# A token-mixing megakernel on one core: score units moved into an attention's opening, clearing moved, rows gathered five ahead

### What is the reference?

```
# 16-wide attention (L0a, L1b)
q, k = rope(q), rope(k)
scores = einsum('bqhd,bkhd->bhqk', q, k) * SM_SCALE        # masked causally
ctx = softmax(scores) @ v ;  out = ctx @ w_dense.T + b_dense

# routed network (L1f, L1g)
scores = sigmoid(x @ gate_w.T) + bias ; topk_w, topk_idx = top_k(scores, 4)
z = silu(x @ Wg[e].T) * (x @ Wu[e].T)                      # every token, its four experts
out = sum over its experts of weight * (z @ Wd[e].T), plus the shared expert
```

### Which lines change?

Three things. The first group's units 0 to 7 of turned scores move from the loop's first round into the opening, on PE between the last twelve fills, on ACT behind the last copies; the loop leaves them out (`FIRST_SEEN`). POOL's clearing moves behind a wait for all eight normalised rows (and, in L0a, behind two other clearings that SP waits for). And `AHEAD` becomes 5 in both routed networks. The change of `OPENING16` is one of order only: the `f` and `k` before the first `s` stand where they stood.

```diff
@@ OPENING16 "PE", last line @@
-        "f f k f k f k f f f f f f f f f f f f"
+        "f f k f k f k f f s f s f s f s f s f s f s f s f f f"
@@ OPENING16 "ACT", last line @@
-        "k k k k k k k k k k"
+        "k k k k k k k k k k s s s s s s s s"
@@
+FIRST_SEEN = sum(token == "s" for token, _ in opening16("PE"))
@@ steps16 @@
             if token == "s":
-                out.append(("S", kv, n))
+                if kv or n >= FIRST_SEEN:
+                    out.append(("S", kv, n))
@@ attention16, gpsimd @@
-                pool.memset(a.vg[:, :, :, :], 0.0).then_inc(a.vg_ready, 1)
-                ...
-                pool.memset(a.stacks[:, :, NH:NQK, 6, 0:3], 1.0).then_inc(a.slots_ready, 1)
                 def second_rest(t):
 ...
                 if first:
                     pool.memset(pad_row[:, :], 0.0).then_inc(pad_step, 1)
                     pool.memset(g.lora.bm[:, :], 0.0).then_inc(g.lora.filled, 1)
+                pool.wait_ge(ln.row_ready, NT)
+                pool.memset(a.vg[:, :, :, :], 0.0).then_inc(a.vg_ready, 1)
+                pool.wait_ge(a.vg_ready, 1)
+                pool.memset(a.vg[:, :, :, HD:HD + 1], 1.0).then_inc(a.vg_ready, 1)
+
+                pool.memset(a.stacks[:, :, :, 6:8, :], 0.0).then_inc(a.slots_ready, 1)
+                pool.memset(a.parts[:, :, :, :], 0.0).then_inc(a.slots_ready, 1)
+                pool.memset(a.zero[:, :], 0.0).then_inc(a.slots_ready, 1)
+                pool.wait_ge(a.slots_ready, 3)
+                pool.memset(a.stacks[:, :, NH:NQK, 6, 0:3], 1.0).then_inc(a.slots_ready, 1)
@@ attention16, scalar, the opening's loop @@
+                    elif token == "s":
+                        exponentials(0, n)
@@ attention16, tensor, the opening's loop @@
+                    elif token == "s":
+                        if n == 0:
+                            pe.wait_ge(a.qkv_read, 2 * NT)
+                            pe.wait_ge(a.stackT_copied, 5 * BLK)
+                        seen(0, n)
@@
-XRING, YRING, PAIRS, AHEAD, EARLY = 3, 3, 3, 4, 3
+XRING, YRING, PAIRS, AHEAD, EARLY = 3, 3, 3, 5, 3
```

### Where does the old version spend its time?

One profiled execution on the slowest core, in us unless ns is written; L12 is line 12 of the kernel. 1 busy time (PEld: TensorE's weight loads), 2 busy tenths in 40 slices (PEclk: granted clock), 3 DMA queues, 4 the chain that ended last, 5 costly groups with the idle time before them and its releaser, 6 DMA issues. The chain is left out here.

```text
span 2699.3 us, 42041 instructions
## 1 busy us (share of the span) xinstructions
PE 2518.7 (93%) x14382; PEld 1749.3 (65%) x14382; DVE 1919.5 (71%) x3640; ACT 1496.0 (55%) x2530; POOL 874.1 (32%) x818
## 2 busy tenths in 40 slices
PE   7899999989999999999999988899868999898996
PEld 5444446768888888888888875566544444465663
DVE  6888634568777777777777677677678887376775
ACT  4778822335555555555555542566447778325663
POOL 2100214255435343434435220355411001014553
PEclk9899999989999999999999998999988999899998
DMA  4000000010000000000000006888820000268888
GB/s 179 1 1 1 1 21 1 1 52 20 21 25 21 20 28 17 24 17 24 17 24 23 15 1 233 272 195 203 188 94 1 1 1 2 78 216 258 200 198 212
DMA packets 68719, 196.23 MB, mean 73 GB/s; under 512 B 8960, under 2 KB 9728, under 8 KB 63392
## 3 DMA queue, kind: packets, MB, share of 16 engines
q1 hardware_dynamic: 47456, 144.25, 15.9%
q0 software_dynamic: 21056, 49.30, 9.9%
HBM read 153.14 MB, written 40.37 MB: 72 GB/s over the span
## 5 line engine op out<-in xcount | busy, mean ns | idle before, releaser
L1510 ACT ACTIVATE L1a_ph<-single 128x512 fp32r<-128x512 f32 (+3 forms) x384 | 174.3, 489 | 182.0 <-PE single L1595 181.3
L1501 ACT ACTIVATE L1a_probs<-pair,L1a_least 128x128 f32<-128x128 f32 (+7 forms) x256 | 189.9, 744 | 73.4 <-DVE L1a_least L1646 72.3
L1652 DVE TENSOR_TENSOR L1a_pl<-single,L1a_ph 128x512 fp32r<-128x512 f32 (+3 forms) x384 | 199.5, 549 | 42.3 <-ACT L1a_ph L1510 41.7
L1668 DVE SCALAR_TENSOR_TENSOR x<-single,L1a_rinv,x 128x512 f32<-128x512 f32 x256 | 189.5, 745 | 56.1 <-PE single L1251 55.8
L1478 POOL TENSOR_TENSOR L1a_swapped<-L1a_swapped,L1a_sin 128x512 f32<-128x512 f32 x80 | 129.3, 1617 | 296.2 <-ACT L1a_swapped L1542 296.2
L1646 DVE TENSOR_REDUCE L1a_least<-pair 128x1 f32<-128x128 f32 (+7 forms) x256 | 190.7, 750 | 42.9 <-PE pair L1584 42.3
L538 ACT ACTIVATE L0a_probsT<-pair 128x896 f32<-128x896 f32 (+2 forms) x192 | 148.9, 811 | 55.9 <-PE pair L677 44.1
L538 ACT ACTIVATE L1b_probsT<-pair 128x896 f32<-128x896 f32 (+2 forms) x192 | 148.9, 811 | 54.9 <-PE pair L677 43.0
L837 DVE CUSTOM_DVE_ANT_0 single<-single,later 128x384 f32<-128x384 f32 (+1 forms) x256 | 155.4, 646 | 20.6 <-PE single L654 20.2
L1595 PE MATMUL single<-ident,L1a_probs 128*128 128x128 f32 x1152 | 169.0, 274 | 0.8 <-DVE L1a_pl L1652 0.4
L1249 PE MATMUL single<-L1a_xh,L1a_wh 128*128 128x512 f32 x384 | 159.2, 415 | 0.0
(11 more groups left out here) (545 smaller groups left out, 7061.2 us busy)
## 6 DMA issues: line engine op xcount, KB each, us to landing
L1f_wd<-in_L1f_w SPq DMA_DIRECT2D x48, 512.0 KB
L1g_wd<-in_L1f_w SPq DMA_DIRECT2D x48, 512.0 KB
L1a_raw<-in_L1a_w SPq DMA_DIRECT2D x80, 256.0 KB, 2.6
L1f_store<-in_L1f_w SPq DMA_DIRECT2D x16, 1024.0 KB, 9.0
L1g_store<-in_L1f_w SPq DMA_DIRECT2D x16, 1024.0 KB, 9.8
sum<-L0a_pad_row SPq DMA_DIRECT2D x2, 2304.0 KB, 17.2
sum<-x SPq DMA_DIRECT2D x16, 256.0 KB
x<-sum SPq DMA_DIRECT2D x16, 256.0 KB, 6.3
```

The lines of the kernel that those rows point to most:

```text
L1501: act.activation(probs[:, u % 2, 0:n], g.pair[u % 2][:, 0:n], ACT.Exp, bias=least[:, u % 4:u % 4 + 1], scale=-1.0, accum_out=rsum[:, h % 2 ...
L1510: act.activation(p_tile(ph, u, i), turned_bank(u, i), ACT.Copy).then_inc(p_high, 1)
L1652: dve.tensor_tensor(p_tile(pl, u, i), turned_bank(u, i), p_tile(ph, u, i).bitcast(F32), ALU.subtract)\
L1668: dve.scalar_tensor_tensor(out=g.x[:, t, :], in0=aux_bank(("O", h, t)), scalar=rinv[:, h % 2, t:t + 1], in1=g.x[:, t, :], op0=ALU.mult, op ...
```

### What were the times without the change?

| | |
|---|---|
| median of 3 runs | 2701.8 us (2691.83 to 2703.66) |
| profiled execution | 2701.01 us, span 2699.3 us |
| mean granted TensorE clock | 0.971 |
| PE busy | 2518.7 us (93%) |
| DVE busy | 1919.5 us (71%) |
| ACT busy | 1496.0 us (55%) |
| POOL busy | 874.1 us (32%) |
| L0a | from 9.5 us, its loop from 108.9 |
| L1f | its blocks from 1684 to 1949 us |
| L1b | from 1973.1 us, its loop from 2069.6 |
| L1g | its blocks from 2410 to 2676 us |

### What was predicted before the run?

TensorE was taken to bound the kernel, with late gathers stalling it in the routed stages. 2701.0 − 26 (gathers) − 2.1 (clearing) + 1.0 (opening) = 2674 us, range 2660 to 2692.

### What happened to the run time?

Change in run time: -1.3%.

The changed kernel takes 2666.3 us (median of 4 runs, 2665.39 to 2668.64) against 2702.7 (4 runs, 2691.83 to 2711.87): a ratio of 0.9868 [0.9831, 0.9906], 1.3% faster. Its profiled execution took 2668.64 us, span 2666.9.

| us | L0a | L0f | L0b | L0g | L1a | L1f | L1b | L1g |
|---|---|---|---|---|---|---|---|---|
| before | 370.7 | 51.0 | 73.4 | 52.0 | 1059.0 | 352.5 | 372.2 | 353.3 |
| after | 370.6 | 52.0 | 73.9 | 52.0 | 1057.1 | 340.3 | 370.9 | 334.9 |

The account below looks back on a forecast made before the run.

Parts of the forecast that it names:

- the range: Whole program: 2660 to 2692 us, from the full gain to the least gain with the opening at its worst.
- Part A: Routed stages L1f and L1g: gathers five blocks ahead remove most late-gather excess, −26 us, bounds −37.1 and −16.
- 18.0 us of busy time: L1f, 1712 to 1732: DMA engines busy 0.90 of 20 us, against 15.4 us for three blocks at undisturbed pitch.
- the 11.1 us that I left as late gathers: Excess expected to remain in the routed stages: 3.2 us early in L1f, 5.1 early in L1g, 2.8 later.
- my first rival: Early routed stage: DMA engines are full, so gathers give only 16 us; 2684 us in all, chance 0.20.
- Part B: Start of L1b: clearing moved behind the rows brings the first projection earlier, −2.1 us, bounds −2.9 and 0.
- The open question beside it: Both attentions: whether bias additions beside the moved clearing are held; if each was, up to 2.8 us each, +1.5 in all.
- Part C: Attention openings: eight units moved there from the loop, +0.5 us per attention, +1.0 in all, bounds −0.6 and +8.
- a sign of being wrong: Attention loop: the ninth unit coming 2 us earlier or later would show the opening's estimate wrong.
- the bad end: Attention openings: clock low in the last twelve row scores as well, loop starts 3.5 us late, +4 per attention.
- What I priced as a risk: Loop's head: clock falling to 1.2 GHz there costs 1.6 us more, giving +1.3 per attention.
- the slower case: Attention openings: exponentials hold TensorE's queue behind unit 2, +4 per attention, +8; 2707 us without gather gain, chance 0.05.

Follow-up runs that it names:

- e1: Kernel before with gathers five ahead (AHEAD = 5) and nothing else: 2663.9 us, ratio 0.9864 to before.
- e10: The changed kernel run once more with no edit: 2664.0 us, ratio 0.9867 to the kernel before.
- e5: Kernel before, four ahead, without gate and up loads of experts 8 to 15 (expert 7's used instead): 2676.7 us, ratio 0.9915.
- e6: Changed kernel with an extra 512 KB copy in device memory beside each of the eight expert loads: 2679.3 us, ratio 0.9925 to before.
- e3: Kernel before with only the eight units moved into the opening: 2704.0 us, ratio 1.001 to before.
- e2: Kernel before with only GpSimd's clearing moved behind the rows: 2701.2 us, ratio 0.9998 to before.
- e4: Changed kernel with the moved units spread to the opening's end so no row score waits behind them: 2660.8 us, ratio 0.985 to before.
- e9: Changed kernel's gathers and clearing, units left in the loop, filler matmuls behind the opening's last twelve row scores: 2656.9 us, ratio 0.9848 to before.
- e11: Second run of the changed kernel with units spread to the opening's end and filler matmuls in the loop's head: 2656.8 us, ratio 0.9842 to before.

### Why was the prediction right, and where its sum was off?

The forecast of 2674 was 7.7 us too high, the result within the range, and the order of the parts as said: gathers nearly all, clearing and opening near nothing.

**Part A, −26 forecast.** The place and the way were right: same work, the gathers' waits gone, and but for the two short waits for down weights, 1.2 and 0.6 us, nothing new in their place. The size was not. Blocks 5 to 46 gave −16.6 and −16.7, −33.3 in all, and −36.3 and −36.2 in the traces of e1 and e10. The step that was mis-sized is the reading of the earlier trace rows that 18.0 us of busy time of the DMA engines, in a cycle of three blocks, is work that a pitch of 15.4 us can't hold. It holds it: the same cycle ran in 15.4 us, at a share of 1.05 and 350 GB/s. e5 shows the reading wrong from the other side: with the loads gone the share is 0.88 at 200 GB/s. The share counts the time that packets are under way, and it can pass 1; it was no capacity. Of the 11.1 us that I left as late gathers, the changed kernel's trace has an excess of 3.8, in which only 0.3 is a wait for a gather, e1's 0.8 and e10's 0.9. The lead of 9.9 us was enough for landings of 8.7. That there is an edge not far off is shown by e6: half a megabyte more per expert costs 13 us, but through the down weights, which my first rival didn't name.

The trace of after would have shown a larger gain but for one thing that isn't the change's: from the small add of L1f to its first block's turn it takes 67.0 us, before 63.0, at a clock of 0.50 over 1680 to 1686. The changed kernel again (e10) needs 63.0 there, and the executions with and without the gathers changed lie between 62.4 and 67.0 in the two stages (before 63.0 and 63.8, e1 65.6 and 65.5, e3 65.4 and 63.8). TensorE was busy 5.85 of those 6 us at half the clock; before and in e10 the clock is 1.00 in that place. It moves with the execution and belongs to no part; what decides whether the clock falls there stays open.

**Why the early waits were there** was only half argued in the prediction. e5 parts it: about 24 of the 37 us needed the expert loads, and the rest, some 13, is there without them, in waits of under a microsecond, where only down weights, gathers and scatters are under way and the lead is 4.8 us. Five ahead cures both (e1), so a rival that reckoned with the loads alone would have missed a third.

**Part B, −2.1 forecast.** The trace has 8.38 − 6.27 = 2.11 us at the first projection, bound by the weights' landing as worked out; of the stage's time 1.3 is kept in the changed kernel's first trace, nothing in e10's, and 1.2 in e2. The price before was itself not fixed: the same clearings hold L157 for 3.06 us before and in e3, but for 2.17 in e1 and e5. Between runs the part can't be told from nothing. The open question beside it is closed: the bias addition at 1971.28 runs wholly beside the clearing of 2.24 us and takes 0.69 us, the median of all eight being 0.69 (before: 0.68). The trace agrees with the rule of the Trainium skill, SBUF — State Buffer, "Who interferes with whom", by which a VectorE instruction with at most one input in SBUF, outside the two-port modes, does not contend with GpSimd.

**Part C, +1.0 forecast (−0.6 to +8).** The steps held: unit 2 waits for the first exponential; the loop's first fill is 1.9 us later behind the last stack copy (2.4 forecast). The ninth unit, with the 2.1 us of part B taken out of L1b, comes 0.8 us later there by the changed kernel's trace, 2.1 by e10's and 2.4 by e3's (where the clearing isn't moved), where I had 0.5 and had called 2 us or more a sign of being wrong. But in these differences the clock of the two traces is mixed. At the same clock the order costs about 0.7 us in each attention, near the 0.5: the mechanism held. Alone (e3) the part cost 3.1 us in the median, between my value and the bad end, though its interval includes no cost. What I priced as a risk, the low clock in the loop's head, is there: 0.57 over 2058 to 2066. It was there before in another place, at the opening's end. Moving units from one thin stretch thins another.

So the price of this part is its order, that is, the exponentials that hold TensorE's queue: small, not the 4 us of the slower case. e4's order turns it into a small gain; its program takes 3.1 us less than the gathers alone, with the clearing in it. Larger than either is the clock, whose mean over the stretch the part left as it was (0.75 to 0.83 before and after it): with fillers the stretch takes 17.0 us in the spread order and 17.3 in the loop, and the whole is 7 us shorter (e9 and e11 to e10).

The sum with the sizes of the changed kernel's trace: 2701.0 − 33.3 for the blocks + 2.8 for the rest of the two routed stages (in it the 4.0 by chance) − 1.3 in L1b − 0.5 in the five others is 2668.7, against the profiled 2668.6. Part A alone was 7.3 us off in this trace; the forecast is 5.4 us off its time because the rest of the routed stages, by chance, took 2.8 back.

### What carries over to other kernels?

A gather's lead is to be set against its landing time under load, not against the mean: here 8.7 us of landing, at most 10.4, against leads of 4.8 and 9.9, and the whole gain of 1.3% lay in that one number. A share of busy DMA engines near 0.9 is no proof that they are full; to know, put more load on, and see which transfer comes late. Before work is moved into a thin stretch of TensorE, look at the granted clock there and in the stretch that it leaves: matmuls whose result nothing reads gave 2 to 3 us in each attention, where moving the work cost 0.7 as it was done and won 0.3 to 0.8 in the better order.

### What did the runs show of the hardware that I had not expected?

- The DMA share passed 1 (1.05 over 15.4 us, 350 GB/s) beside a TensorE that never stood still, and was 0.88 at 200 GB/s once the expert loads were gone.
- About 13 us of excess needed no expert loads: with landings of 4.4 us, at most 5.9, against a lead of 4.8, gathers came up to 0.9 us late seven times per stage in e5.
- Down weights of 512 KB, issued behind larger loads by the same engine, landed in 12.0 us in e6, while no gather took over 10.1.
- A stretch of identical work before L1f's and L1g's first block took 62.4 to 67.0 us from one execution to another. In the slowest it had the clock at 0.50.
- A single add of 128x8 was held for 2.2 to 3.1 us by a clearing, in different executions, and an add of 128x512 with one input in PSUM was not held at all by the same one.
- The stretch of an attention from the last stack copy to the ninth unit took 20.4 or 19.6 us with the same instructions, at a mean granted clock of 0.75 or 0.83.
